# Convolution stage pipelined over its four batches, and a head loop of 15 passes with the 16th behind it

## What was changed

The separate block of constant loads at the program's start goes, and its loads and casts join the convolution stage, behind the loads of x. There the four batches are interleaved on all engines, with two buffers for the projections and one set of small tiles for each batch; nine matmuls on a zero tile stand ahead of the first. The scaling by the batch norm and the residual become one VectorE instruction a batch, and the norm's shift is added later, to the sums and with the convolution's result. Padding and pooling alternate by batch, and GpSimd's subtraction for the image waits for the last pooling. The kernels are mixed in two chunks, of 4 and 5 taps; VectorE rather than GpSimd computes their low part. The transposes of a batch stand between the convolutions of the next. The clock-holding matmuls ahead of the convolution go from 60 to 36 and 30, in two places. The two blocks of the stage become one.

In the head stage one loop of 15 passes replaces the nested loops, with the pass number's quotient and remainder as addresses, and the 16th pass stands behind it, with constants for its counts and without the ahead steps. The diff, cut:

```diff
+                sp.dma_start(PG[:, :], d["pg_w"]).then_inc(ld_first, 16)
                 for b in range(B):
                     sp.dma_start(X[:, b * N:(b + 1) * N], d["x"][:, b * N:(b + 1) * N]).then_inc(ld_x[b], 16)
+                sp.dma_start(ident[:, :], d["ident"]).then_inc(ld_c, 16)
                 sp.dma_start(EX[:, :, :].rearrange("p e n -> p (e n)"), d["experts"]).then_inc(ld_e, 16)
+                for dst, src in ((maskf[:, :, :], d["masks"]), (lohi[:, :], d["lohi"]), (tri[:, :], d["tri"]), (below[:, :], d["below"])):
...
+                act.wait_ge(root_known, 1)
+                nc.scalar.activation(root[:, :], root[:, :], ACT.Sqrt).then_inc(root_known, 1)
...
+                nc.gpsimd.memset(root[:, :], 1.0).then_inc(root_known, 1)
                 nc.gpsimd.memset(XP[:, :, :, :], 0.0).then_inc(zeroed, 1)
+                flat = lambda x, b: x[:, b, :, :].rearrange("p h w -> p (h w)")
+                pool.wait_ge(pooled, B)
+                for b in range(B):
+                    pool.wait_ge(image_high, b + 1)
+                    nc.gpsimd.tensor_tensor(flat(XPL, b), flat(XP, b), flat(XPH, b).bitcast(F32), ALU.subtract)\
+                        .then_inc(image_low, 1)
...
+                pe.wait_ge(warm_set, 1)
+                for _ in range(9):
+                    nc.tensor.matmul(P[7][:, :], warm[:, 0:128], warm[:, :], start=True, stop=True)
+                project(0)
+                project(1)
+                gram(0)
+                project(2)
+                middle(0)
+                gram(1)
+                weight(0)
+                project(3)
+                middle(1)
+                output(0)
+                gram(2)
+                weight(1)
+                middle(2)
+                output(1)
+                gram(3)
+                weight(2)
+                middle(3)
+                output(2)
+                weight(3)
+                output(3)
+                pe.wait_ge(ld_w, 16 * 10)
+                pe.wait_ge(ld_c, 16 * 5)
+                pe.wait_ge(wy_copied, 2 * B)
...
+                hold_clock(nc, P[7], ident, 36)
...
+                def turn(b):
+                    for u in range(2 * b, 2 * b + 2):
+                        pe.wait_ge(conv_added, u + 1)
+                        if u >= 2:
+                            pe.wait_ge(t_copied, u - 1)
+                        for t in range(4):
+                            k = (4 * u + t) * 128
+                            last = nc.tensor.transpose(P[4 + u % 2][:, t * 128:(t + 1) * 128], X[:, k:k + 128], ident[:, :])
+                        last.then_inc(t_ready, 1)
+
+                hold_clock(nc, P[7], ident, 30)
+                for k, (b, n) in enumerate(jobs):
                     pe.wait_ge(image_low, b + 1)
-                    pe.wait_ge(kernel_low, b + 1)
+                    pe.wait_ge(kernel_low, k + 1)
+                    first, end = CHUNKS[n]
                     for h in range(2):
...
+                        if n == len(CHUNKS) - 1:
+                            last.then_inc(conv_ready, 1)
+                    if b and n == 0:
+                        turn(b - 1)
+                turn(B - 1)
...
+                dve.wait_ge(ld_first, 16 * 6)
+                add_bias(0)
+                add_bias(1)
+                keep_gram(0)
+                add_bias(2)
+                scale_middle(0)
+                keep_gram(1)
+                bias_of(0)
+                add_bias(3)
+                scale_middle(1)
+                moments(0)
+                keep_gram(2)
+                bias_of(1)
+                scale_middle(2)
+                moments(1)
+                keep_gram(3)
+                bias_of(2)
+                scale_middle(3)
+                moments(2)
+                bias_of(3)
+                link(moments(3))
+
...
                 for b in range(B):
+                    k = b * N
+                    nc.vector.scalar_tensor_tensor(out=X[:, k:k + N], in0=WY[:, k:k + N], scalar=sc[:, 0:1], in1=X[:, k:k + N],
+                                                   op0=ALU.mult, op1=ALU.add).then_inc(bn_done, 1)
+                    if b == 0:
+                        nc.vector.tensor_tensor(sc[:, 1:2], mv[:, 0:1], sc[:, 0:1], ALU.mult).then_inc(gn_stats, 1)
+                dve.wait_ge(gn_stats, 1)
...
+                for b in range(B):
+                    nc.vector.tensor_scalar(XP[:, b, 1:1 + HW, 1:1 + HW],
+                                            X[:, b * N:(b + 1) * N].rearrange("p (h w) -> p h w", h=HW),
+                                            gmv[:, b, 0:1], gq[:, b:b + 1], ALU.subtract, ALU.mult).then_inc(padded, 1)
+                    dve.wait_ge(padded, b + 1)
                     link(nc.vector.tensor_tensor(pr[:, b, :, :], XP[:, b, 1:1 + HW:2, 1:1 + HW],
                                                  XP[:, b, 2:2 + HW:2, 1:1 + HW], ALU.add))
                     nc.vector.tensor_tensor(pp[:, b, :].rearrange("p (h w) -> p h w", h=16), pr[:, b, :, 0::2],
                                             pr[:, b, :, 1::2], ALU.add).then_inc(pooled, 1)
+
...
+                def low_kernel(k):
+                    b, n = jobs[k]
+                    dve.wait_ge(kernel_high, k + 1)
+                    nc.vector.tensor_tensor(part(KDL, b, n), part(KD, b, n), part(KDH, b, n).bitcast(F32), ALU.subtract)\
+                        .then_inc(kernel_low, 1)
+
+                for k, (b, n) in enumerate(jobs):
+                    if b >= 2 and n == 0:
+                        dve.wait_ge(kernel_low, len(CHUNKS) * (b - 1))
+                    cols = slice(CHUNKS[n][0] * C, CHUNKS[n][1] * C)
+                    link(nc.vector.tensor_scalar(KD[:, b % 2, cols], EX[:, 0, cols], lg[:, b, 0:1], None, ALU.mult))
                     for e in range(1, E1):
-                        ins = nc.vector.scalar_tensor_tensor(out=KD[:, b % 2, :], in0=EX[:, e, :], scalar=lg[:, b, e:e + 1],
-                                                             in1=KD[:, b % 2, :], op0=ALU.mult, op1=ALU.add)
+                        ins = nc.vector.scalar_tensor_tensor(out=KD[:, b % 2, cols], in0=EX[:, e, cols], scalar=lg[:, b, e:e + 1],
+                                                             in1=KD[:, b % 2, cols], op0=ALU.mult, op1=ALU.add)
                         if e < E1 - 1:
                             link(ins)
+                        if e == 2 and k:
+                            low_kernel(k - 1)
                     ins.then_inc(mixed, 1)
-                    if b >= 2:
-                        add_conv(nc, dve, b - 2)
-                add_conv(nc, dve, B - 2)
-                add_conv(nc, dve, B - 1)
+                    if b and n == len(CHUNKS) - 1:
+                        add_conv(b - 1)
+                low_kernel(len(jobs) - 1)
+                add_conv(B - 1)
 
 
 
...
+    @staticmethod
+    def left_out(q, ahead):
+
+        return not ahead if q is None else ahead and isinstance(q, int)
 
...
-                with nc.Fori(0, B - 1, engines=[sp.engine], hint_back_edge=True) as b:
-                    with nc.Fori(0, NQ - 1, engines=[sp.engine], hint_back_edge=True) as g:
-                        one_pass(g + 1, b, b * NQ + g)
-                    one_pass(0, b + 1, b * NQ + (NQ - 1))
-                with nc.Fori(0, NQ, engines=[sp.engine], hint_back_edge=True) as g:
-                    one_pass(g + 1, B - 1, g + (B - 1) * NQ)
+                with nc.Fori(0, FINAL, engines=[sp.engine], hint_back_edge=True) as q:
+                    one_pass((q + 1) % NQ, (q + 1) // NQ, q)
+                one_pass(None, None, FINAL)
                 for name in plan.sem:
...
-                with nc.Fori(0, B, engines=[pe.engine], hint_back_edge=True) as b:
-                    with nc.Fori(0, NQ, engines=[pe.engine], hint_back_edge=True) as g:
-                        one_pass(g, b * NQ + g)
+                with nc.Fori(0, FINAL, engines=[pe.engine], hint_back_edge=True) as q:
+                    one_pass(q % NQ, q)
+                one_pass(FINAL % NQ, FINAL)
...
-        ld_c, emptied, conv_c, rows2 = [ctx.enter_context(nc.semaphore(n)) for n in ("ld_c", "emptied", "conv_c", "rows2")]
-        with nc.sbuf_tensor("maskf", [128, 7, 128], F32) as maskf, nc.Block() as block:
-            @block.sync
-            def _(sp):
-                sp.dma_start(ident[:, :], d["ident"]).then_inc(ld_c, 16)
-                sp.dma_start(lohi[:, :], d["lohi"]).then_inc(ld_c, 16)
-                sp.dma_start(tri[:, :], d["tri"]).then_inc(ld_c, 16)
-                sp.dma_start(below[:, :], d["below"]).then_inc(ld_c, 16)
-                sp.dma_start(maskf[:, :, :], d["masks"]).then_inc(ld_c, 16)
-
-            @block.vector
-            def _(dve):
-                dve.wait_ge(ld_c, 80)
-                nc.vector.tensor_copy(identb[:, :], ident[:, :]).then_inc(conv_c, 1)
-                nc.vector.tensor_copy(both[:, :, :], maskf[:, :, :]).then_inc(conv_c, 1)
-                dve.wait_ge(conv_c, 2)
```

(137 more changed lines are left out.)

244 lines of the change are left out of this document (101 added, 143 removed).

## The program it belongs to

```python
# layer 1: non-local block, then batch norm over all four batches
theta_x = einsum('ic,bcn->bni', theta_w, xf) + theta_b
phi_x = einsum('ic,bcn->bin', phi_w, xf) + phi_b[None, :, None]
g_x = einsum('ic,bcn->bni', g_w, xf) + g_b
f = einsum('bni,bim->bnm', theta_x, phi_x) / n
y = einsum('bnm,bmi->bni', f, g_x)
wy = einsum('ci,bihw->bchw', w_w, y) + w_b[None, :, None, None]
x = (wy - mean) * rsqrt(var + BN_EPS) * gamma + beta + x
# layer 2, on the group norm of x, and added to x: a 3x3 convolution whose kernel is mixed per batch from 8 experts
xp = x.reshape(B, C, POOL, H // POOL, POOL, W // POOL).mean(axis=(3, 5))
freq = einsum('bchw,hi,wj->bcij', xp, M, M)[..., :LOW, :LOW].reshape(B, C, LOW * LOW)
f = sigmoid(relu(freq @ w_f1 + b_f1) @ w_f2 + b_f2)[..., 0]
route = softmax(relu(f @ w_r1 + b_r1) @ w_r2 + b_r2, axis=-1)
dyn_k = einsum('be,eoihw->boihw', route, experts)
out = vmap(conv_one)(x, dyn_k)
# layer 5, 16 heads, three branches
o1 = _attn(q, k1, v1, causal[None, None])
o2 = _attn(q, ks, vs)
o3 = _attn(q, kw, vw, winmask[None, None])
o = g[:, 0] * o1 + g[:, 1] * o2 + g[:, 2] * o3
t = t + o.transpose(0, 2, 1, 3).reshape(B, T, N_HEAD * VDIM) @ Wproj
```

## Baseline

| | |
|---|---|
| time, median of 3 runs | 2710.51 us (2709.5 to 2711.89) |
| the profiled execution's own time | 2713.5 us |
| its span in the profile | 2711.1 us |
| mean granted TensorE clock | 0.937 of full speed |
| TensorE matmul busy | 2402.8 us (89%) |
| VectorE busy | 1848.4 us (68%) |
| ScalarE busy | 1435.4 us (53%) |
| GpSimd busy | 1311.8 us (48%) |
| head pass, residual to residual | 110 us |

### Its profile

How to read it: one execution, slowest core, us unless ns; L and a number is a source line. 1 busy time by engine, 2 the same in 40 slices (tenths; PEclk the granted TensorE clock), 3 DMA queues, 4 the chain that set the end, 5 groups by cost and what they waited for, 6 DMA issues and landing times. The chain is left out here.

```text
span 2711.1 us, 52559 instructions
## 1 busy us (share of the span) xinstructions
PE 2402.8 (89%) x17007; PEld 1743.4 (64%) x17007; DVE 1848.4 (68%) x3647; ACT 1435.4 (53%) x2524; POOL 1311.8 (48%) x999
## 2 busy tenths in 40 slices
PE   5598996856799999999999999999999999999867
PEld 3366663544567767666676766767667666676656
DVE  2767764677486776867768677686775867767636
ACT  1114553333366657666576665766656666566323
POOL 0213782000246647456474573755736557475445
PEclk8698997866999999999999999999999999999779
DMA  3004210011432121111211202122021120211233
GB/s 115 1 6 94 58 38 9 1 46 58 102 96 48 35 52 36 44 34 38 52 36 43 54 17 53 36 44 56 15 52 36 44 56 15 52 36 44 73 111 106
DMA packets 85091, 131.69 MB, mean 49 GB/s; under 512 B 16224, under 2 KB 60768, under 8 KB 84624
## 3 DMA queue, kind: packets, MB, share of 16 engines
q1 hardware_dynamic: 81328, 123.16, 18.1%
q0 software_dynamic: 3024, 7.43, 0.9%
q10 hardware_dynamic: 656, 0.09, 0.0%
HBM read 63.49 MB, written 20.79 MB: 31 GB/s over the span
## 5 line engine op out<-in xcount | busy, mean ns | idle before, releaser
L2511 ACT ACTIVATE a_PT<-PS 128x512 f32<-128x512 f32 (+1 forms) x1111 | 588.6, 564 | 361.5 <-PE PS L2376 238.8
L2229 POOL TENSOR_TENSOR a_KT<-a_PT 128x256 f32<-128x256 f32 (+2 forms) x179 | 356.4, 2001 | 470.1 <-ACT a_PT L2511 461.0
L2580 DVE TENSOR_REDUCE a_NM<-PS 128x2 fp32r<-128x512 f32 (+2 forms) x528 | 300.0, 612 | 146.6 <-PE PS L2320 83.1
L2229 POOL TENSOR_TENSOR a_KT<-a_KT,a_PT 128x2048 f32<-128x2048 f32 (+3 forms) x128 | 392.0, 3062 | 8.8
L2370 PE MATMUL PS<-a_QH,a_K 128*128 128x512 f32 (+3 forms) x768 | 292.1, 390 | 0.0
L2592 DVE TENSOR_REDUCE a_MX<-PS 128x1 f32<-128x512 f32 (+3 forms) x432 | 265.9, 665 | 32.7 <-PE PS L2335 18.1
L2370 PE MATMUL PS<-a_QH,a_KSW 128*128 128x192 f32 (+3 forms) x848 | 270.3, 340 | 12.1 <-DVE a_NM L2580 10.4
L2335 PE MATMUL PS<-a_K,a_QH 128*128 128x512 f32 (+3 forms) x768 | 252.3, 404 | 9.4 <-DVE a_K L2567 8.0
L2371 PE MATMUL PS<-a_QL,a_K1B 76*128 76x512 f32 (+3 forms) x768 | 259.3, 348 | 0.0
L2320 PE MATMUL PS<-a_KSW,a_QH 128*128 128x256 f32 (+2 forms) x1056 | 205.8, 307 | 4.1 <-DVE a_QL L2564 4.1
L2320 PEld LDWEIGHTS PS<-a_KSW,a_QH 128*128 128x128 f32 x1056 | 170.2, 194 | 50.5 <-DVE a_NM L2580 19.5
(11 more groups left out here) (431 smaller groups left out, 5312.1 us busy)
## 6 DMA issues: line engine op xcount, KB each, us to landing
a_KWB<-a_KSW SPq DMA_DIRECT2D x68, 256.0 KB, 3.3
a_K1B<-a_K SPq DMA_DIRECT2D x32, 512.0 KB, 5.4
a_XC<-latents SPq DMA_DIRECT2D x17, 512.0 KB, 3.8
a_CKS<-latents SPq DMA_DIRECT2D x17, 512.0 KB, 4.6
a_CF<-latents SPq DMA_DIRECT2D x17, 448.0 KB, 4.2
slots<-in_empty_slots SPq DMA_DIRECT2D x1, 5160.0 KB, 18.7
f_XB<-slots SPq DMA_DIRECT2D x8, 645.0 KB, 4.8
c_EX<-in_experts SPq DMA_DIRECT2D x1, 4608.0 KB, 17.8
```

Source lines behind the costliest of these rows:

```text
L2229: nc.gpsimd.tensor_tensor(total, one_in, other_in, ALU.add).then_inc(s["added"], 1)
L2511: nc.scalar.activation(PT[:, to:to + width], turning(key)[:, 0:width], ACT.Exp).then_inc(s["taken"], 1)
L2580: nc.vector.tensor_reduce(NM[:, i, DH:].rearrange("p (h x) -> p h x", x=3)[:, h:h + 2, x], ring(key)[:, 0:2 * w].rearrange("p (h n) -> p h ...
```

## Expected

The convolution stage was taken as nearly serial before its first convolution matmul, the head stage's passes as TensorE-bound. About 37 us plus 18 us gave 55 us less: 2655 us, range 2638 to 2674.

## Measured

Change in run time: -2.6%.

The changed kernel takes 2643.27 us (median of 4, 2641.52 to 2644.29) where the kernel before takes 2711.2 us (median of 4, 2709.5 to 2720.09): a ratio of 0.9742, 95% interval 0.972 to 0.9764, so 68 us less. 2655 us had been forecast, with a range of 2638 to 2674.

The account below looks back on a forecast made before the run.

Parts of the forecast that it names:

- First projection 7.5 us earlier: Convolution stage start: without the constant-load block and with x loaded almost first, first projection at 16.1 us minus about 7.5.
- Interleaving the four batches, minus 12: Convolution stage, first projection to normalisation at 64.3 us: TensorE's work of about 8 us a batch sets the pace, minus 12.
- Fused scaling, minus 2.5: Convolution stage: one fused pass replaces scaling and adding, minus 2.5 us.
- Padding and pooling, minus 9: Convolution stage: paired per batch with GpSimd held back, 17.3 us falls to 8.5, minus 9.
- Convolution from routing to its end, minus 6: Convolution stage's end: chunked kernel mixing starts convolution about 6 us earlier; VectorE becomes the limit; minus 6 us in all.
- The last head pass, minus 18: Sixteenth head pass: dropping work for a seventeenth saves some 28 us of TensorE's 104.9, of which 18 was counted.
- Nothing for the single loop: Head stage: the 15 other passes do the same work, so the single loop counts for 0 us.
- The rival, 4 us more a pass for the counter's arithmetic: Head loop: address arithmetic and code give back 60 us, about 2715; chances only overall: within 0.2% 0.02, slower 0.03.

## Looking back

### Why the forecast total was nearly right and some of its terms were not

The forecast was 55 us less, 37 in the convolution stage and 18 in the last head pass; 68 us were measured. The main cause is the convolution stage: by the marks of the two traces it gives 42.0 of the 70.0 us between the spans, 18.8 of them by the stretch in which the four batches were interleaved. Three stalls of ScalarE, which went without being aimed at, give 14.0. The 16th pass without its ahead steps (work for a pass that never comes) gives 6.5, and the handover behind it 2.9. The nearness of the total is in part luck: the last-pass term was nearly twice too large and the convolution stage's sum 5 too small, which cancel in part, and the stalls had no term at all.

- **First projection 7.5 us earlier.** 5.3 (16.13 to 10.79 us). TensorE was 5.45 us idle and last waited for the small vector of scales, which ScalarE issues behind four other loads. The nine matmuls on a zero tile end ahead of this wait, at 5.3 us, and the clock was at 0.50 again from 10.79 to 14 us.
- **Interleaving the four batches, minus 12.** The stretch from first projection to known scale went from 48.1 to 29.4 us, minus 18.8. The mechanism was right, the term mis-sized: it set TensorE's own work at about 8 us a batch. That is what the third and fourth batch show before (7.9 us each), but with the output matmuls mostly at the lower clock, 3.46 and 3.33 us; in the interleaved order these take 1.98, and the four batches' work lies in 26.7 us, 6.7 a batch. The output matmuls of one batch, before and after:

```profile
47.35 3.46 PE L194 MATMUL PS<-c_X,c_WE 128*128 128x512 f32 x4 [0.37 <-ACT c_WE L155]
```

```profile
28.43 1.98 PE L280 MATMUL PS<-c_X,c_WE 128*128 128x512 f32 x4
```

  With the old order put back, and the early loads and matmuls on zeros kept, the stage ended 23.3 us later: its granted clock was 0.50 in most of that stretch, with TensorE busy some 4 of every 5 us, and three of four batches' projections took 3.78 us rather than 2.05. The Trainium skill states on "TensorE: Matmul & The Clock Gate", in the part on the clock gate: an array that has been idle runs at 1.2 GHz and a busy one at 2.4. The traces agree in the main, 0.50 behind waits and 1.00 in the gapless order; one stretch of the serial order, busy 3.53 of 5.00 us, still had 0.98.
- **Fused scaling, minus 2.5.** 15.7 to 13.2 us, as forecast.
- **Padding and pooling, minus 9.** 17.3 to 7.7 us, minus 9.6, and by the reason given: with GpSimd's subtraction let loose again, and nothing else changed, the stretch took 17.0 us, single additions 3.00 us rather than 0.69. The Trainium skill's "GPSIMD Engine Reference", section on specifications, says that GpSimd shares its interfaces to the on-chip memory with VectorE and contends with instructions of two inputs there; the slowed additions have two, so this trace agrees.
- **Convolution from routing to its end, minus 6.** The routing chain gave 0.9 us and the part from the first mixing to the attention stage 4.9 (77.3 to 72.5 us), 5.8 together. The mechanism held too: with kernels mixed in two chunks the convolution's first matmul came 9.2 us behind the first mixing, where it had come 15.8 behind, and TensorE then waited 6.1 us in all for VectorE's low parts. The first matmul, before and after:

```profile
128.70 0.63 PE L316 MATMUL PS<-c_XPH,c_KDH 128*128 128x512 f32 x1 [1.95 <-POOL c_KDL L341]
```

```profile
84.98 0.48 PE L360 MATMUL PS<-c_XPH,c_KDH 128*128 128x512 f32 x1 [2.48 <-DVE c_KDL L496]
```

- **The last head pass, minus 18.** This step failed. The pass lost 6.5 us (110.77 to 104.28) and the handover to the next stage 2.9. The step took TensorE's lost work, put at 28 us, and cut it by a guess for GpSimd. TensorE lost less, 23.7 us of busy time at the full clock (107.18 to 83.53, the latter with GpSimd's additions cut short), and above all it no longer set the pass's length. GpSimd's additions for the last sum run 21.42 us in one row, and TensorE idles 6.44 us behind them (timelines of the kernel after):

```profile
2439.13 21.42 POOL L2339 TENSOR_TENSOR a_KT<-a_KT,a_PT 128x2048 f32<-128x2048 f32 x6 [1.03 <-ACT a_PT L2621]
```

```profile
2460.61 1.93 PE L2510 MATMUL PS<-a_KT,a_ones 128*32 128x512 f32 x8 [6.44 <-POOL a_KT L2339]
```

  The same row of additions took 21.25 us in the kernel before, under TensorE's work, which filled 20.63 us of that stretch:

```profile
2500.88 21.25 POOL L2229 TENSOR_TENSOR a_KT<-a_KT,a_PT 128x2048 f32<-128x2048 f32 x6
```

  With GpSimd's additions of this pass cut to 4 columns each, which leaves most of its sums out, the pass fell to 91.5 us.
- **Nothing for the single loop.** In the sense of the step this holds: on the new convolution stage, the nested loops with 16 full passes took 2656.3 us, and one flat loop of 16 full passes 2653.9, intervals overlapping; from pass 1 to pass 15 they took 1550.9 and 1551.5. But against the kernel before the loop periods shrank all the same, by 16.2 us, of which 14.0 were three stalls of ScalarE at the changes of batch, 5.85, 5.85 and 5.37 us long. Moving one small load to ScalarE in the kernel before took them away too (ratio 0.9962, interval 0.994 to 0.9983), while moving a load the other way, in the kernel with nested loops on the new convolution stage, did not bring them back. What is shown is that 4 or 5 instruction packets travel on a DMA queue in just those stretches of the loop, among 1.36 MB of loads; where the stalls were gone there was none, but for one packet at one change of batch. Why the code is fetched again in one kernel and not in the others, and whether the loads delay it, is open. The Trainium skill's "Runtime: NRT & Kernel Launch", section on instruction fetch, has a taken branch whose target lies outside the two blocks of code held stall for a fetch by DMA; that fits the packets, but ScalarE's same nested loops stalled in one kernel and not in four others.
- **The rival, 4 us more a pass for the counter's arithmetic.** No sign of it: 110.71 us a pass against 110.76.

### What to carry to other kernels

Where TensorE waits between small dependent products, price interleaving by the trace at both clocks: here the order with gaps ran mostly at 0.50 and the one without at 1.00. When one engine's work leaves a pass, look for the longest unbroken row of another engine's work at the pass's end and take that as the new length. List the periods of a hardware loop before trusting one of them: a stall at three changes of batch was 14 us of this kernel, and one moved load removed it.

### What the runs showed that was not expected

- A ScalarE stall of over 5 us at an outer branch, with 4 or 5 instruction packets on a DMA queue, that went away with one moved load, under the same nested loops.
- Periods of 112.4 us instead of 110.7 stand in five places of the two traces (three before, two after), away from changes of batch; no run explains them.
- The attention stage, with the same instructions, starts at either clock. Two traces with that stage's start at 148.5 and 148.4 us reach the first head residual 12.8 us apart (786.21 and 799.04), and what decides it stays open. The windows from 200 to 240 us of the kernel with one flat loop of 16 passes, and then of the same with ScalarE's loops nested:

```profile
200.00:220.00 20.00, 18.48 (x159) 12.51 (x158) 16.98 (x37) 9.03 (x14) 7.60 (x4) 1.00 0.00 1
220.00:240.00 20.00, 20.00 (x177) 14.47 (x176) 15.67 (x30) 13.36 (x22) 16.97 (x8) 1.00 0.00 1
```

```profile
200.00:220.00 20.00, 18.71 (x88) 11.46 (x88) 12.36 (x24) 5.24 (x8) 0.51 (x1) 0.50 0.01 1
220.00:240.00 20.00, 20.00 (x120) 13.68 (x120) 11.73 (x23) 7.64 (x12) 10.20 (x5) 0.65 0.00 1
```
